# Splitting the expert stage's normalisation between ScalarE and GpSimd, and a new order of TensorE's work in the focal output stage

## The chip, the cores and the metric

The kernel runs on one core of a Trainium2 chip. Its time is the device time of one execution in microseconds (us). Below, PE is TensorE (PEld its weight loads), DVE is VectorE, ACT is ScalarE, POOL is GpSimd and SP is SyncE.

## The reference

Input x is 32 images of 56 x 56 pixels with 128 channels, all fp32. Two layers follow one another, and each has a spatial part and a part per token:

```
x = x + window_attention(ln(x))            # 7x7 windows, shifted, 4 heads
t = t + top2_of_8_experts(ln(t))           # router, softmax, two best experts mixed
x = x + focal_modulation(ln(x))            # depthwise convolutions 3, 5, 7, gates
t = t + batchnorm_recurrent(ln(t))         # y = sigmoid(bn(W x) + y V^T)
```

The focal part computes, from the context `ctx_all` that the convolutions made and the query `q`:

```
modulator = ctx_all @ Wh + bh
x_out = layernorm(q * modulator) * gamma + beta
x = x + (x_out @ Wp + bp)
```

## The kernel before

The kernel has six stages, one after the other, and each ends before the next begins. Each engine has its own instruction stream, and the streams meet in semaphores. `hold(engine, sem, value, ticks)` is a wait. An engine runs its stream in order, so whatever stands behind a wait on that engine waits too. Every stage runs its steps through `run_steps`: a few steps written out, a loop whose body holds several steps, and a few written out at the end.

**Expert stage** (`expert_stage`, 112 groups `n` of 7 tiles `t` of 128 tokens). For each group DVE computes mean and variance, POOL the reciprocal root (`scale`, L663 and L665), DVE the product of negated mean and root (`negate`, L768), and ACT the normalised tokens (`norm`, L708), one tile per instruction, two groups ahead of the group being mixed. PE transposes them (`turn`, L914), computes router logits (L922) and, for each tile, the outputs of the eight experts in two halves (L933). DVE scales and adds up four experts from PSUM (L826, L828) and adds the rest (`add_odd` L867, `add_others` L873); it also does the 15 routing steps of the next group in between. ACT scales the other four experts (`pick`, L727), and POOL adds these up pairwise (`pair` L671, `join` L679). PSUM and the small SBUF buffers are double, so each engine can be at most two tiles ahead of the next.

**Focal output stage** (`focal_output_stage`, 224 steps `n`, seven to an image, 14 in the body of the loop). The pieces of one step, by engine, in the order of each stream:

- PE: `project(n+1)` (L1920, L1921), `modulator(n+10)` (L1906), `gram_of(n-3)` (L1927), `turn_context(n+11)` (L1899)
- ACT: `context_out(n+11)` (L1731), `square(n+8)` (L1737), `norm_z(n-2)` (L1746)
- DVE: `residual(n)` (L1821), `y_mean(n+1)` (L1802), `negate(n-2)`, `y_mean_square(n+1)`, the variances, `x_parts(n)` (L1829), `gate(n+9)` (L1795), `x_statistics(n)` (L1835)
- POOL: `roots(n+1)` (L1707), `add_bias(n+2)` (L1699)

The waits that matter for the order are these. `turn_context(n)` writes the one PSUM bank `pt` and waits for `context_out(n-1)`. `modulator(n)` waits for `context_out(n)` and, as `pm` has two banks, for `gate(n-2)`. `gate(n)` waits for `modulator(n)`. `project(n)` waits for `residual(n-2)`, and at the first step of an image for the gates and squares of the whole image. `y_mean(n)` waits for `project(n)`. `gram_of(n)` waits for `norm_z(n)`. `norm_z(n)` waits for `negate(n)`.

Of the kernel before, what the change touches and what calls it, by code (L numbers as in the profile page):

```python
# [18 lines left out]
ALU = mybir.AluOpType  # L19
# [527 lines left out]
def expert_stage(nc, B, x1, router_w, router_b, expert_w, expert_b, erank, ident, x2):  # L547
# [12 lines left out]
    ROUTE_OPS = 15  # L560
    GAP_READY = 8

    U = 4
    S = Stage(nc, "moe")
    with S.ctx:
# [38 lines left out]
        x_in = S.sems("x_in", 4)  # L604
        stats_part, stats = S.sem("stats_part"), S.sem("stats")
        eps_added, rstd_done, normed = S.sem("eps_added"), S.sem("rstd_done"), S.sem("normed")
        nmean_done = S.sem("nmean_done")
        turned, xT_out = S.sems("turned", 2), S.sems("xT_out", 2)
        logits_made = S.sem("logits_made")
        routing = S.sem("routing")  # L610
# [41 lines left out]
        @block.gpsimd  # L652
        def _(pool):
            pool.memset(halfneg[:], -0.5).then_inc(filled, 1)
            pool.memset(xn[:], 1.0).then_inc(filled, 1)
            pool.wait_ge(filled, 2)

            def scale(n, first):
                a = n.slot(2)
                if first >= 2:  # L660
                    hold(pool, normed, n.val(T, -T), ticks)
                hold(pool, stats, n.val(1, 1), ticks)
                pool.tensor_scalar(rstd[:, a, :], mv[:, a, :, 1], EPS, None, ALU.add).then_inc(eps_added, 1)  # L663
                pool.wait_ge(eps_added, n.val(1, 1))
                pool.tensor_tensor(rstd[:, a, :], rstd[:, a, :], halfneg[:], ALU.pow).then_inc(rstd_done, 1)  # L665

            def pair(n, t, first):

                b = (n.off * T + t) % 2
                hold(pool, scaled_ready, n.val(T, t + 1), ticks)  # L670
                pool.tensor_tensor(paired[:, b, :, :], scaled[:, b, 0:2, :], scaled[:, b, 2:4, :], ALU.add)\  # L671
                    .then_inc(paired_ready, 1)

            def join(n, t, first):
                b = (n.off * T + t) % 2
                if first >= 1 or t >= 2:
                    hold(pool, mixed, n.val(T, t - 1), ticks)
                pool.wait_ge(paired_ready, n.val(T, t + 1))
                pool.tensor_tensor(others[:, b, :], paired[:, b, 0, :], paired[:, b, 1, :], ALU.add)\  # L679
                    .then_inc(others_ready, 1)  # L680

            def step(n, first, last):
                if first == 0:
                    for k in range(2):
                        scale(n + k, k)
                for t in range(T):
                    pair(n, t, first)
                    join(n, t, first)
                    if t == 0 and last < -2:
                        scale(n + 2, first + 2)  # L690

            run_steps(pool, N, U, step, 4)

        @block.scalar
        def _(act):
            def front(n, first):
                if first >= 1:
                    act.wait_ge(expert_done[0], n.val(T, -T))
                    act.sem_inc(ticks, 1)
                for b, (t0, t1) in enumerate(HALVES):  # L700
                    act.wait_ge(turned[b], n.val(1, 1))
                    act.activation(xnT[:, n.slot(2), t0:t1, :], px[:, b, 0:(t1 - t0) * P], ACT.Copy).then_inc(xT_out[b], 1)

            def norm(n, t):
                a = n.slot(2)
                if t == 0:
                    hold(act, nmean_done, n.val(1, 1), ticks)
                act.activation(xn[:, a, t, 0:C - 1], xin[:, n.slot(4), t, 0:C - 1], ACT.Identity,  # L708
                               bias=nmean[:, a, t:t + 1], scale=rstd[:, a, t:t + 1]).then_inc(normed, 1)

            def shares(n):
                act.wait_ge(routing, n.val(ROUTE_OPS, GAP_READY))
                act.activation(share[:, 0, :], gap[:], ACT.Sigmoid, scale=-1.0)
                act.activation(share[:, 1, :], gap[:], ACT.Sigmoid).then_inc(shares_ready, 1)

            def pick(n, t, first):

                b = (n.off * T + t) % 2
                if first >= 1 or t >= 2:
                    act.wait_ge(paired_ready, n.val(T, t - 1))  # L720
                    act.sem_inc(ticks, 1)
                if t == 0:
                    hold(act, routing, n.val(ROUTE_OPS, ROUTE_OPS), ticks)
                act.wait_ge(expert_done[1], n.val(T, t + 1))
                for e in range(4):
                    g = gate[:, n.slot(2), t, 4 + e:5 + e]
                    ins = act.activation(scaled[:, b, e, :], pe_out[:, b, 1, e * C:(e + 1) * C], ACT.Identity, scale=g)  # L727
                ins.then_inc(scaled_ready, 1)

            def step(n, first, last):  # L730
                if first == 0:
                    act.wait_ge(filled, 2)
                    for k in range(2):
                        for t in range(T):
                            norm(n + k, t)
                    front(n, 0)
                    shares(n)
                for t in range(T):
                    pick(n, t, first)
                    if last < -1:  # L740
                        if t == 0:
                            front(n + 1, first)
                        if t == 3:
                            shares(n + 1)
                    if t >= 3 and last < -2:
                        norm(n + 2, 2 * (t - 3))
                        if t < T - 1:
                            norm(n + 2, 2 * (t - 3) + 1)

            run_steps(act, N, U, step, 4)  # L750

        @block.vector
        def _(dve):
# [11 lines left out]
            def negate(n):  # L765
                a = n.slot(2)
                hold(dve, rstd_done, n.val(1, 1), ticks)
                dve.scalar_tensor_tensor(out=nmean[:, a, :], in0=mv[:, a, :, 0], scalar=-1.0, in1=rstd[:, a, :],  # L768
                                         op0=ALU.mult, op1=ALU.mult).then_inc(nmean_done, 1)

            def layer_stats_end(n):
# [103 lines left out]
            def step(n, first, last):  # L875
                if first == 0:
                    for k in range(3):
                        if k >= 1:
                            negate(n + k - 1)
                        if k == 2:  # L880
                            hold(dve, normed, n.val(T, T), ticks)
                        layer_stats(n + k, 0, T)
                        layer_stats_end(n + k)
                    for k in range(ROUTE_OPS):
                        route(n, k)
                more = last < -1
                for t in range(T):
                    mix(n, t, first, more)
                    if last < -2 and t == 2:
                        negate(n + 2)  # L890
                    if last < -3 and t == 5:
                        hold(dve, normed, n.val(T, 2 * T), ticks)
                        layer_stats(n + 3, 0, 4)
                    if last < -3 and t == 6:
                        layer_stats(n + 3, 4, T)
                if not more:
                    add_odd(n, T - 1)
                    add_others(n, T - 1)
                if last < -3:
                    layer_stats_end(n + 3)  # L900
# [4 lines left out]
        def _(pe):  # L905
            pe.wait_ge(const_in, CONSTS + BIASES)

            def turn(n, first):
                hold(pe, normed, n.val(T, T), ticks)
                for b, (t0, t1) in enumerate(HALVES):  # L910
                    if first >= 1:
                        pe.wait_ge(xT_out[b], n.val())
                    for t in range(t0, t1):
                        ins = pe.transpose(px[:, b, (t - t0) * P:(t - t0 + 1) * P], xn[:, n.slot(2), t, :], idn[:])  # L914
                    ins.then_inc(turned[b], 1)
# [651 lines left out]
def focal_output_stage(nc, B, ctx_all, q, x2, Wh, bh, gamma, beta, Wp, bp, ident, x3, gram):  # L1567
# [11 lines left out]
    with S.ctx:  # L1579
# [302 lines left out]
        def _(pe):  # L1882
# [48 lines left out]
            def step(n, first, last):  # L1931
                if first == 0:
                    for k in range(11):
                        turn_context(n + k, k)
                        if k:
                            modulator(n + k - 1, k - 1)
                    project(n, 0)
                if last < -1:
                    project(n + 1, first + 1)
                if last < -10:  # L1940
                    modulator(n + 10, first + 10)
                if first >= 3:
                    gram_of(n - 3, first - 3, last - 3)
                if last < -11:
                    turn_context(n + 11, first + 11)
                if last == -1:
                    for k in (2, 1, 0):
                        gram_of(n - k, first - k, last - k)
# [405 lines left out]
```

## Time and the profile before

| what | value |
|---|---|
| median of 3 runs | 9499.02 us (9495.3 to 9545.45) |
| profiled execution | 9545.45 us, its span 9543.7 us |
| granted TensorE clock over the span | 0.965 |
| expert stage | about 1890 to 3910 us of the span |
| focal output stage | about 6430 to 7670 us of the span |
| busy over the span | PE 88%, DVE 68%, POOL 55%, ACT 50% |

A busy share over the whole span mixes six stages with different limits, so each stage has to be read by itself. The granted clock is the share of TensorE's full clock (2.4 GHz) that the chip granted; 0.50 is 1.2 GHz.

### The profile page before, as it was taken

The page shows a single profiled execution, that of the slowest core. Times are in us where ns is not written, and L with a number is a line of the kernel's source. Part 1 is how long each engine was busy: PE and PEld are TensorE (multiplying, and loading weights), DVE is VectorE, ACT ScalarE, POOL GpSimd, SP SyncE. Part 2 cuts the span into 40 slices and gives each one's busy share as a digit, 9 for nine tenths or more (in the row PEclk, how much of TensorE's full clock was granted, in tenths as well). Part 3 has the DMA queues.
Part 4 walks back from the last instruction along what each step waited for, and adds up shares of the span by engine and source line. Part 5 has one row for each costly group of instructions (what it writes and reads, how often), then busy time and mean ns, then how long its engine had stood idle before and what let it go on. Part 6 is the DMA issues. An engine that isn't in the chain of part 4 may idle for free. (4 is left out here: it accounts for less than half of the span.)

```text
span 9543.7 us, 325583 instructions
## 1 busy us (share of the span) xinstructions
PE 8419.0 (88%) x109727; PEld 5278.6 (55%) x109727; DVE 6475.2 (68%) x21703; ACT 4774.4 (50%) x13237; POOL 5262.2 (55%) x6270
## 2 busy tenths in 40 slices
PE   7999999888888888688599999997888888888888
PEld 6777777644444444466355555546777755555554
DVE  8999999899999999778255555556777732222222
ACT  5666666566666666588233333334444533333333
POOL 8999999755555555677122222224555544444444
PEclk9999999999999999899799999998988989999999
DMA  1222222211111111488444444438777712222222
GB/s 52 56 56 56 56 56 56 58 47 53 53 51 52 53 51 55 126 265 275 154 148 168 150 151 164 149 112 177 176 170 175 163 50 57 56 56 56 56 56 53
DMA packets 798450, 960.01 MB, mean 101 GB/s; under 512 B 323882, under 2 KB 662635, under 8 KB 774380
## 3 DMA queue, kind: packets, MB, share of 16 engines
q1 hardware_dynamic: 798060, 956.25, 35.2%
q14 instruction: 322, 2.64, 0.1%
q8 instruction: 68, 1.11, 0.0%
HBM read 576.90 MB, written 455.45 MB: 108 GB/s over the span
## 5 line engine op out<-in xcount | busy, mean ns | idle before, releaser
L933 PE MATMUL moe_pe_out<-moe_we,moe_xnT 128*128 128x512 f32 x3136 | 1522.7, 617 | 244.1 <-DVE moe_acc L828 236.2
L1538 PE MATMUL conv_pc<-conv_c,conv_toep 128*128 128x432 f32 (+1 forms) x3584 | 1371.5, 535 | 0.0
L2100 ACT ACTIVATE rec_yT<-rec_ph 128x32 f32<-128x32 f32 x3136 | 620.1, 198 | 1240.9 <-PE rec_ph L2221 1240.9
L1400 POOL TENSOR_TENSOR conv_g<-conv_c,conv_gate 128x896 f32<-128x896 f32 x128 | 365.4, 2855 | 1473.1 <-DVE conv_out L1501 1371.0
L727 ACT ACTIVATE moe_scaled<-moe_pe_out,moe_gate 128x128 f32<-128x128 f32 x3136 | 893.5, 368 | 546.6 <-PE moe_pe_out L933 543.1
L933 PEld LDWEIGHTS moe_pe_out<-moe_we,moe_xnT 128*128 128x128 f32 x3136 | 550.2, 193 | 1046.1 <-issue 1046.1
L2221 PE MATMUL rec_ph<-rec_yT,rec_vt 128*32 128x32 f32 x25080 | 843.4, 207 | 196.0 <-ACT rec_yT L2100 121.2
L1538 PEld LDWEIGHTS conv_pc<-conv_c,conv_toep 128*128 128x128 f32 x3584 | 671.8, 190 | 602.8 <-issue 602.8
L2147 DVE COPY rec_xT<-rec_pin 128x512 f32<-128x512 f32 x196 | 135.6, 692 | 1241.0 <-PE rec_pin L2193 1241.0
L282 POOL TENSOR_SCALAR att_xn<-att_xin,att_mv,att_rstd 128x128 f32<-128x128 f32 x1024 | 900.0, 892 | 54.2 <-POOL att_rstd L278 54.2
L671 POOL TENSOR_TENSOR moe_paired<-moe_scaled 128x256 f32<-128x256 f32 x784 | 583.9, 745 | 574.4 <-ACT moe_scaled L727 526.3
L2221 PEld LDWEIGHTS rec_ph<-rec_yT,rec_vt 128*32 128x32 f32 x25080 | 495.3, 108 | 649.3 <-ACT rec_yT L2100 610.1
L2252 PE MATMUL rec_p_idle<-rec_idle_x,rec_idle_w 128*32 128x256 bf16 (+1 forms) x9408 | 718.2, 299 | 0.0
L1707 POOL TENSOR_TENSOR mod_rstd<-mod_var,mod_halfneg 112x8 f32<-112x8 f32 x226 | 372.3, 1647 | 539.8 <-DVE mod_var L1811 325.4
L2075 POOL TENSOR_SCALAR rec_xn<-rec_xin,rec_mv,rec_rstd 128x127 f32<-128x127 f32 x784 | 635.4, 825 | 41.5 <-POOL rec_rstd L2072 41.5
L1434 ACT ACTIVATE conv_c<-conv_pc,conv_gap 64x448 f32<-64x448 f32 x512 | 322.4, 630 | 633.4 <-PE conv_pc L1538 628.6
L1426 ACT ACTIVATE conv_c<-conv_pc,conv_gap 128x448 f32<-128x448 f32 x512 | 296.9, 631 | 484.7 <-PE conv_pc L1538 484.6
L2070 POOL TENSOR_SCALAR rec_rstd<-rec_mv 128x4 f32<-128x4 f32 x196 | 45.7, 233 | 892.7 <-DVE rec_mv L2142 863.4
L1538 PE MATMUL conv_pc<-conv_cin,conv_toep 128*128 128x448 f32 x1024 | 416.6, 548 | 102.7 <-DMA conv_toep<-rows_dram 100.1
L1920 PE MATMUL mod_pz<-mod_wpx,mod_yT 128*112 128x129 f32 x1792 | 408.6, 324 | 85.2 <-ACT mod_sq L1737 45.1
L679 POOL TENSOR_TENSOR moe_others<-moe_paired 128x128 f32<-128x128 f32 x784 | 365.6, 466 | 175.8 <-DVE moe_acc L873 135.2
L305 ACT ACTIVATE att_prT<-att_pb 128x512 f32<-128x512 f32 x512 | 299.0, 597 | 264.5 <-PE att_pb L494 264.1
(201 smaller groups left out, 20288.9 us busy)
## 6 DMA issues: line engine op xcount, KB each, us to landing
conv_toep<-rows_dram SPq DMA_DIRECT2D x32, 2304.0 KB, 14.0
c<-foc_cs SPq DMA_DIRECT2D x32, 1856.0 KB, 15.7
conv_cin<-c SPq DMA_DIRECT2D x32, 1856.0 KB, 9.1
ctx_all<-conv_out SPq DMA_DIRECT2D x32, 1792.0 KB, 6.6
att_xin<-x_windows SPq DMA_DIRECT2D x512, 98.0 KB
x<-att_x1s SPq DMA_DIRECT2D x1024, 49.0 KB
moe_xin<-x SPq DMA_DIRECT2D x112, 448.0 KB, 3.6
x<-moe_acc SPq DMA_DIRECT2D x112, 448.0 KB, 2.7
```

Of the source, the lines that this page charges most:

```text
L282: ins = pool.tensor_scalar(xn[:, a, t, :], xin[:, s, t, :], mv[:, a, t, 0:1], rstd[:, a, t:t + 1], ALU.subtract, ALU.mult)
L671: pool.tensor_tensor(paired[:, b, :, :], scaled[:, b, 0:2, :], scaled[:, b, 2:4, :], ALU.add)\
L679: pool.tensor_tensor(others[:, b, :], paired[:, b, 0, :], paired[:, b, 1, :], ALU.add)\
L727: ins = act.activation(scaled[:, b, e, :], pe_out[:, b, 1, e * C:(e + 1) * C], ACT.Identity, scale=g)
L933: pe.matmul(pe_out[:, b, half, :], xnT[:, n.slot(2), t, :], we[:, half * 4:half * 4 + 4, :].rearrange("d e c -> d (e c)"), start=True, sto ...
L1538: ins = pe.matmul(pc[k][:, half, 0:HALF * wide].rearrange("p (b i) -> p b i", i=wide)[:, :, i0:i1], w, tile[:, b, i0 + away:i1 + away], st ...
L1707: pool.tensor_tensor(rstd[:, n.slot(2), :], var[:, n.slot(2), :], halfneg[0:TOK, :], ALU.pow).then_inc(rstd_done, 1)
L1920: pe.matmul(pz[0:TOK, b, t, 0:C + 1], tile_of(yT, m, c, t), wpx[:], start=True, stop=True)
L2075: ins = pool.tensor_scalar(xn[:, a, t, 0:C - 1], xin[:, n.slot(4), t, 0:C - 1], mv[:, a, t, 0:1], rstd[:, a, t:t + 1], ALU.subtract, ALU.mult)
L2100: act.activation(yT[:, a, cs], ph[:, a, cs], ACT.Sigmoid).then_inc(moved, 1)
L2221: ins = pe.matmul(ph[r:r + 32, n.slot(2), cs], vt[:, r:r + 32], before, start=False, stop=True, skip_group_check=True)
L2252: pe.matmul(p_idle[r:r + 32, 0:384 if t >= 2 * SUB else 256], idle_w[:, r:r + 32], idle_x[:, 0:384 if t >= 2 * SUB else 256], start=True, ...
```

## The change

Two edits are made in two stages.

In the expert stage the normalised tokens of tiles 0 to 4 (`TP = 5`) are made by POOL with one `tensor_scalar` each (subtract the mean, multiply by the root), and ACT keeps tiles 5 and 6. POOL's five stand between `pair` and `join` of tiles 1 to 5. POOL also waits once per group for the transposes of the group before (`turned[1]`). `negate` works on two columns where it had seven. ACT's two come together after tile 4, and its `shares` moves from after tile 3 to after tile 2. PE's `turn` waits for both writers.

In the focal output stage PE's order within a step is changed: `modulator(n+10)` and `turn_context(n+11)` now stand ahead of `project(n+1)`.

```
+    TP = 5
...
-                    hold(pool, normed, n.val(T, -T), ticks)
+                    hold(pool, normed_act, n.val(1, -1), ticks)
...
+            def norm(n, t):
+                a = n.slot(2)
+                if t == 0:
+                    hold(pool, rstd_done, n.val(1, 1), ticks)
+                pool.tensor_scalar(xn[:, a, t, 0:C - 1], xin[:, n.slot(4), t, 0:C - 1], mv[:, a, t, 0:1],
+                                   rstd[:, a, t:t + 1], ALU.subtract, ALU.mult).then_inc(normed, 1)
...
                 for t in range(T):
                     pair(n, t, first)
+                    if 1 <= t <= TP and last < -2:
+                        norm(n + 2, t - 1)
                     join(n, t, first)
                     if t == 0 and last < -2:
                         scale(n + 2, first + 2)
+                        hold(pool, turned[1], n.val(1, 1), ticks)
...
-            def norm(n, t):
+            def norm(n):
                 a = n.slot(2)
-                if t == 0:
-                    hold(act, nmean_done, n.val(1, 1), ticks)
-                act.activation(xn[:, a, t, 0:C - 1], xin[:, n.slot(4), t, 0:C - 1], ACT.Identity,
-                               bias=nmean[:, a, t:t + 1], scale=rstd[:, a, t:t + 1]).then_inc(normed, 1)
+                hold(act, nmean_done, n.val(1, 1), ticks)
+                for t in range(TP, T):
+                    ins = act.activation(xn[:, a, t, 0:C - 1], xin[:, n.slot(4), t, 0:C - 1], ACT.Identity,
+                                         bias=nmean[:, a, t:t + 1], scale=rstd[:, a, t:t + 1])
+                ins.then_inc(normed_act, 1)
...
-                        if t == 3:
+                        if t == 2:
                             shares(n + 1)
-                    if t >= 3 and last < -2:
-                        norm(n + 2, 2 * (t - 3))
-                        if t < T - 1:
-                            norm(n + 2, 2 * (t - 3) + 1)
+                    if t == 4 and last < -2:
+                        norm(n + 2)
...
-                hold(pe, normed, n.val(T, T), ticks)
+                hold(pe, normed_act, n.val(1, 1), ticks)
+                pe.wait_ge(normed, n.val(TP, TP))
...
+                if last < -10:
+                    modulator(n + 10, first + 10)
+                if last < -11:
+                    turn_context(n + 11, first + 11)
                 if last < -1:
                     project(n + 1, first + 1)
-                if last < -10:
-                    modulator(n + 10, first + 10)
                 if first >= 3:
                     gram_of(n - 3, first - 3, last - 3)
-                if last < -11:
-                    turn_context(n + 11, first + 11)
```

## Rows read from the trace of the kernel before

**Rows 1.** Two stages: length, busy us (x instructions) of each engine, PEclk, DMA share, GB/s.

```profile
1890.00:3910.00 2020.00, 1741.04 (x5488) 825.55 (x5488) 1872.02 (x8066) 1305.26 (x4369) 1154.08 (x1795) 0.97 0.16 52
6430.00:7670.00 1240.00, 1028.36 (x6724) 860.81 (x6724) 899.22 (x4487) 572.70 (x1345) 650.93 (x456) 0.87 0.76 168
```

**Rows 2.** Timeline of PE, one focal step: start us, us, instruction, [idle before].

```profile
6802.21 0.62 PE L1899 MATMUL mod_pt<-mod_idn,mod_cin 112*128 112x112 f32 x4
6802.67 0.39 PE L1920 MATMUL mod_pz<-mod_wpx,mod_yT 128*112 128x129 f32 x2
...
6804.14 0.27 PE L1921 MATMUL mod_pz<-mod_mean,mod_sq 128*112 128x1 f32 x2
6804.27 1.00 PE L1906 MATMUL mod_pm<-mod_cT,mod_wh 128*128 128x448 f32 x2
6805.73 1.13 PE L1927 MATMUL mod_pg<-mod_z 112*128 112x129 f32 x8 [0.47 <-ACT mod_z L1746]
6806.70 0.62 PE L1899 MATMUL mod_pt<-mod_idn,mod_cin 112*128 112x112 f32 x4
```

**Rows 3.** Timeline of ACT in the same step.

```profile
6803.04 0.54 ACT L1731 ACTIVATE mod_cT<-mod_pt 128x448 f32<-128x448 f32 x1 [1.94 <-PE mod_pt L1899]
...
6803.95 1.64 ACT L1746 ACTIVATE mod_z<-mod_xin,mod_nmean,mod_rstd 112x128 f32<-112x128 f32 x4
```

**Rows 4.** Timeline of DVE: a gate in that step; mean and gate of another.

```profile
6801.90 1.06 DVE L1795 SCALAR_TENSOR_TENSOR mod_yT<-mod_pm,mod_hcol,mod_qT 128x224 f32<-128x224 f32 x3
...
7173.13 0.16 DVE L1802 COPY mod_mean_y<-mod_pz 112x4 f32<-112x4 f32 x1 [1.02 <-PE mod_pz L1921]
...
7174.86 1.06 DVE L1795 SCALAR_TENSOR_TENSOR mod_yT<-mod_pm,mod_hcol,mod_qT 128x224 f32<-128x224 f32 x3
```

**Rows 5.** Timeline of PE in a stretch at granted clock 0.50.

```profile
7464.30 0.75 PE L1920 MATMUL mod_pz<-mod_wpx,mod_yT 128*112 128x129 f32 x2
...
7466.72 1.84 PE L1906 MATMUL mod_pm<-mod_cT,mod_wh 128*128 128x448 f32 x2
7468.35 1.93 PE L1927 MATMUL mod_pg<-mod_z 112*128 112x129 f32 x8
7470.07 0.95 PE L1899 MATMUL mod_pt<-mod_idn,mod_cin 112*128 112x112 f32 x4
7470.82 0.43 PE L1920 MATMUL mod_pz<-mod_wpx,mod_yT 128*112 128x129 f32 x2
```

**Rows 6.** Stretches in the focal output stage, columns as in the first group.

```profile
7307.10:7313.90 6.80, 4.15 (x31) 3.28 (x30) 0.93 (x4) 3.55 (x8) 0.43 (x1) 1.00 1.09 169
7313.90:7320.70 6.80, 6.46 (x26) 5.67 (x27) 6.70 (x37) 1.65 (x4) 4.69 (x4) 0.50 0.91 279
...
7348.00:7378.80 30.80, 26.48 (x200) 22.08 (x199) 24.71 (x124) 17.80 (x42) 17.70 (x13) 1.00 0.79 186
```

**Rows 7.** Waits, 6550 to 7600 us: total us, times, longest; and line L1920.

```profile
DVE mod_xin L1821 <- issue: 76.9, 12, 7.0
...
L1920 PEld LDWEIGHTS mod_pz<-mod_wpx,mod_yT x1792: 172/178/312, 6493.1 to 7655.1; 128*112 128x112 f32 x200
```

**Rows 8.** Groups by line: xcount | busy us, mean ns of one | idle before.

```profile
L2075 POOL TENSOR_SCALAR rec_xn<-rec_xin,rec_mv,rec_rstd 128x127 f32<-128x127 f32 x784 | 635.4, 825 | 41.5 <-POOL rec_rstd L2072 41.5
...
L873 DVE TENSOR_TENSOR moe_acc<-moe_acc,moe_others 128x128 f32<-128x128 f32 x784 | 336.3, 429 | 0.1
...
L867 DVE TENSOR_TENSOR moe_acc<-moe_acc,moe_odd 128x128 f32<-128x128 f32 x784 | 254.0, 324 | 0.2
```

**Rows 9.** Timelines of POOL and of DVE in the attention stage.

```profile
1002.43 3.52 POOL L282 TENSOR_SCALAR att_xn<-att_xin,att_mv,att_rstd 128x128 f32<-128x128 f32 x4 [0.21 <-POOL att_rstd L278]
1006.03 1.28 POOL L287 TENSOR_TENSOR att_xin<-att_xin,att_bproj 128x512 f32<-128x512 f32 x1
...
1003.53 0.98 DVE L394 TENSOR_TENSOR att_sc<-att_sc,att_mx 128x784 f32<-128x784 f32 x1
...
1006.98 1.16 DVE L404 TENSOR_TENSOR att_pr<-att_pr,att_rs 128x784 f32<-128x784 f32 x1
```

More of the change, by code:

```diff
@@ L606, in expert_stage @@
         eps_added, rstd_done, normed = S.sem("eps_added"), S.sem("rstd_done"), S.sem("normed")
-        nmean_done = S.sem("nmean_done")
+        nmean_done, normed_act = S.sem("nmean_done"), S.sem("normed_act")
         turned, xT_out = S.sems("turned", 2), S.sems("xT_out", 2)
@@ L685, in step @@
                         scale(n + k, k)
+                        for t in range(TP):
+                            norm(n + k, t)
                 for t in range(T):
                     pair(n, t, first)
+                    if 1 <= t <= TP and last < -2:
+                        norm(n + 2, t - 1)
                     join(n, t, first)
@@ L732, in step @@
                     act.wait_ge(filled, 2)
-                    for k in range(2):
-                        for t in range(T):
-                            norm(n + k, t)
+                    norm(n)
+                    norm(n + 1)
                     front(n, 0)
@@ L767, in negate @@
                 hold(dve, rstd_done, n.val(1, 1), ticks)
-                dve.scalar_tensor_tensor(out=nmean[:, a, :], in0=mv[:, a, :, 0], scalar=-1.0, in1=rstd[:, a, :],
+                dve.scalar_tensor_tensor(out=nmean[:, a, TP:T], in0=mv[:, a, TP:T, 0], scalar=-1.0, in1=rstd[:, a, TP:T],
                                          op0=ALU.mult, op1=ALU.mult).then_inc(nmean_done, 1)
@@ L880, in step @@
                         if k == 2:
-                            hold(dve, normed, n.val(T, T), ticks)
+                            hold(dve, normed, n.val(TP, TP), ticks)
                         layer_stats(n + k, 0, T)
@@ L891, in step @@
                     if last < -3 and t == 5:
-                        hold(dve, normed, n.val(T, 2 * T), ticks)
+                        hold(dve, normed, n.val(TP, 2 * TP), ticks)
                         layer_stats(n + 3, 0, 4)
```

## The prediction

> **What bounds the kernel now.** I read the busy time of each engine by stage first, because the change touches two of six stages and a busy share over the whole span says nothing about either. In the expert stage DVE is busy 1872 of 2020 us, 93%, and POOL 1154 us, 57% [rows 1]. That stage goes at DVE's pace. In the focal output stage no engine is near full: PE 1028, DVE 899, POOL 651 and ACT 573 of 1240 us, at a granted clock of 0.87 [rows 1]. A stage like that is held by a loop of waits between engines, so I read its timeline next, engine by engine, for one step.
>
> The loop can be closed in the rows. PE's `turn_context` starts at 6802.21; ACT's copy of it starts at 6803.04, and ACT's `norm_z` ends at 6803.95 + 1.64 = 6805.59 [rows 3]; PE's `gram_of`, which had waited 0.47 us for it, starts at 6805.73; the next `turn_context` starts at 6806.70 [rows 2]. From 6802.21 to 6806.70 is 4.49 us, one step. So ACT and PE hold each other: ACT's copy waits for PE's transposes, and these stand in PE's order behind a `gram_of` that waits for ACT. PE does `project` and `modulator` in the meantime.
>
> From the first `project` at 6493.1 to the last at 7655.1 [rows 7] there are 1162 us for 224 steps, 5.19 each. The difference to 4.49 is pauses at the turn of the loop (DVE stood still 12 times, 76.9 us together, 6.4 each [rows 7]), at the first step of an image, and PE at half clock behind them.
>
> **The focal output stage, step by step.** The edit removes nothing and adds nothing; it only moves two pieces of PE's order ahead of `project`. `turn_context(n+11)` no longer stands behind `gram_of(n-3)`, so the loop above is cut. But `modulator(n+10)` brings its own wait to the front: it needs `gate(n+8)`, since `pm` has two banks. Queued behind it on PE are now `turn_context`, `project(n+1)` and `gram_of`, and for `project(n+1)` waits DVE's `y_mean(n+1)`, which stands in DVE's order ahead of `gate(n+9)`. That closes a new loop that turns once per step: `gate(n+8)`, `modulator(n+10)`, `turn_context(n+11)`, `project(n+1)`, `y_mean(n+1)`, `gate(n+9)`. Before, `project(n+1)` stood ahead of the modulator and did not wait for that gate: in the rows `gate(n+8)` ends at 6801.90 + 1.06 = 6802.96, after `project(n+1)` has begun at 6802.67, and the modulator comes only at 6804.27 [rows 2, 4].
>
> The length of the loop at full clock, in us:
> - hand over from DVE to PE, 0.14 (as from ACT's 6805.59 to PE's 6805.73 [rows 2, 3]);
> - `modulator`, 0.82, half of the 7466.72 to 7468.35 that it held PE at granted clock 0.50 [rows 5];
> - `turn_context`, 0.46, from 6802.21 to 6802.67 [rows 2];
> - `project`, 1.74, from 6802.67 to 6804.14 + 0.27 [rows 2];
> - hand over to DVE, 0.14;
> - DVE from the start of `y_mean` at 7173.13 to the end of the gate at 7174.86 + 1.06, 2.79 [rows 4].
>
> The sum is 6.09 where the step is 4.49 now. At half clock the PE terms are 1.63, 0.75 (7470.07 to 7470.82), and for `project` three tiles from 7464.30 to 7466.72, so 3.23 for four, and 0.14 for its tail [rows 5]: 0.14 + 1.63 + 0.75 + 3.37 + 0.14 + 2.79 = 8.82.
>
> Which clock will hold? PE's work in a step at full clock is 0.82 + 0.46 + 1.60 (from 6802.67 to 6804.27) + 0.97 (from 6805.73 to 6806.70) = 3.85 of 6.09 us, 63%. Before, a stretch at full clock in which PE was busy 4.15 of 6.80 us, 61%, was followed by one at half clock; one with 26.48 of 30.80 us, 86%, went on at full clock for its whole length [rows 6]. So full clock at 63% should not last. At half clock PE's work is 1.63 + 0.75 + 3.23 + 1.72 (7468.35 to 7470.07) = 7.33 of 8.82, 83%, and a half-clock stretch with PE busy 6.46 of 6.80 us gave way to the full clock [rows 5, 6]. I take it to alternate, equal times at each level: 2 / (1/6.09 + 1/8.82) = 7.20 us a step. The bounds are 6.09 and 8.82.
>
> In the new loop DVE is idle 0.14 + 0.82 + 0.46 + 1.74 + 0.14 = 3.30 us between gate and `y_mean`, less some 1.5 us for `x_statistics` and `residual` that fall there. These 1.8 us cover part of the 6.4 us that DVE stands still at a turn of the loop; 4.6 stay, for 14 turns 64 us. The other pauses, about 110 of the 155 us now above 4.49 a step, are waits for squares and stores that are done long before in a slower step, and I count them at nothing; their cover is the longer step. The stage then takes 224 x 7.20 + 64 = 1677 us against 1162, 515 more. At full clock throughout it is 224 x 6.09 + 64 = 1428, 266 more; at half clock 224 x 8.82 + 64 = 2040, 878 more.
>
> **The expert stage, step by step.** DVE, which sets the pace, keeps all its instructions: `negate` is one instruction for two columns as for seven. So nothing is gained on the path. ACT loses 5 of 7 normalisations a group, and is not what DVE waits for. POOL gains 5 x 112 = 560. Their form stands in the recurrent stage, subtract and multiply on 128 x 127, 825 ns each [rows 8]: 462 us more, so POOL is busy 1616 of 2020, 80%. Queued behind each on POOL are `join` and the next `pair`; for `join` waits DVE's `add_others` a tile later. POOL's five fit beside the rest in a tile, so I count these delays at nothing; the cover is the room of about one tile that the double buffers give, and if it is gone POOL's excess comes on the path. `shares` after tile 2 makes ACT wait for DVE's routing before tile 3, but the two normalisations that stood there are gone; nothing. `turned[1]` is signalled about a tile before POOL comes to it; nothing.
>
> What can cost is a hold between POOL and DVE. In the attention stage DVE's L404 (128x784, two SBUF inputs) began at 1006.98, inside POOL's two-input addition of 1006.03 to 1007.31, and took 1.16 us; L394 of the same size began at 1003.53, 0.2 to 0.3 us into the second of POOL's four normalisations, and took 0.98 [rows 9]. In the expert stage L873 takes 429 ns where its twin L867 takes 324 [rows 8]: POOL's additions hold it. By these rows a normalisation holds DVE for its first 0.3 us at most. DVE has 24 instructions with two SBUF inputs a group, 2688 in all; POOL would be in such a first part 560 x 0.3 / 2020 = 8.3% of the time, and the mean rest is 0.15 us: 2688 x 0.083 x 0.15 = 33 us. I take that value. The lower end is a gain, if the additions fall elsewhere and L873 comes down to 324: 784 x 0.105 = 82 us.
>
> The Trainium skill says otherwise (page "SBUF — State Buffer", section "SBUF: two separate sides"): the port pair shared by the two engines is an exclusive lock, and whichever starts first, the GpSimd instruction or the VectorE one with two SBUF inputs, has it for its whole length. By that rule L394 would have been held, and here it was not. By the whole length the sum is 2688 x (462 / 2020) x 0.41 = 252 us instead of 33; that is a rival below.
>
> **The sum.** 515 + 33 = 548. Against the profiled execution's own 9545 that is 10093. That execution was the slowest of the three; against the median, 9499 + 548 = 10047.
>
> **Rivals.**
> - The gate loop does not bind (faster). If DVE had its gate 1.6 us before PE asks for it, cutting the old loop would leave DVE's own work, 899 / 224 = 4.0 us a step against 4.49: 110 us less, 9499 - 110 + 33 = 9422. For it speaks that the old loop is really cut; against it that the gate ended 0.3 us after the step of PE had begun [rows 2, 4]. Chance 8%.
> - The clock stays full: 9499 + 266 + 33 = 9798. For it: only a short stretch shows the fall. Chance 18%.
> - The clock stays at half nearly always: 9499 + 878 + 33 = 10410. For it: PE is less busy than anywhere in the stage now. Chance 8%.
> - Normalisations hold DVE for their whole length: 9499 + 515 + 252 = 10266. The later start of `join` would come on top. Against it L394 [rows 9]. Chance 8%.
> - The change does nothing that can be measured, since pauses swallow the loop: 9499 to 9530. Chance 4%.
>
> **How the numbers follow.** The forecast has 54%: 10047 us, its own range 9955 to 10153 (a third of the time at half clock, 6.79 us a step, or two thirds, 7.67 us). The range of 8 in 10 reaches down to a full clock with the expert stage's gain, 9499 + 266 - 82 = 9683, and up to the half clock's 10410. A measurement of this kernel tells 0.5%, 47 us, from no change. Faster 8%, same 4%, slower 88%.
>
> **What would show it.** In the profile after, between `gate` and `modulator`: L1906 waits for DVE's L1795 at nearly every step, 1.5 to 2.2 us each, some 400 us together; L1802 waits for L1921; the waits of L1927 for ACT are gone; the stage's granted clock is near 0.75 and its length near 1750 us. In the expert stage a POOL group of 560 at about 825 ns, L708 down to 224, L873 within 0.05 us of 429 ns, the stage within 2% of 2020 us. I am wrong if L1906 shows no wait for L1795; if the focal step is under 6 us; if the granted clock there stays above 0.9; or if the expert stage moves by over 100 us.

## The result and the profile after

The changed kernel takes 10207.59 us (median of 4 runs, 10199.72 to 10211.29) against 9499.18 us (median of 4) for the kernel before: a ratio of 1.0734, 95% interval 1.0705 to 1.0763. Its profiled execution took 10199.94 us at a granted clock of 0.91.

The two stages touched, first by stage (length, busy us of PE, PEld, DVE, ACT and POOL with instructions, PEclk, DMA share, GB/s); these answer to [rows 1]:

```profile
1840.00:3858.00 2018.00, 1791.75 (x5488) 819.50 (x5488) 1860.20 (x8066) 1088.17 (x3809) 1609.75 (x2354) 0.96 0.16 52
6392.00:8326.00 1934.00, 1445.45 (x6724) 1203.98 (x6724) 895.97 (x4484) 595.24 (x1345) 650.10 (x456) 0.62 0.48 107
```

The expert stage is as long as before (2022 us between the same two points), with 455 us more work on POOL and 217 less on ACT. The focal output stage is 1934 us where it was 1234. DVE and POOL do the same work in it as before; PE's busy time is up from 1028 to 1445 us with the same 6724 instructions, since its clock is 0.62 instead of 0.87. So 700 us of the 708 are in this stage. (The profiled execution of the kernel before was itself 46 us above the median; 43 of them lie in the attention stage, 1878 us there and 1835 us after, with the same code.)

What the engines waited for in the focal output stage (total us, times, longest), where the line numbers are those of the changed file:

```profile
POOL mod_rstd L1719 <- DVE mod_var L1823: 1130.0, 199, 9.8
DVE mod_mean_y L1814 <- PE mod_pz L1933: 779.4, 187, 4.9
...
PE mod_pm L1918 <- DVE mod_yT L1807: 410.4, 198, 6.5
```

The modulator (L1918) now waits for a gate (L1807) at nearly every step, and the mean of y (L1814) waits for `project` (L1933). That is the loop. In the kernel before, PE's waits for the gate (L1906 for L1795) made 2.7 us in all; here they make 447.7 over the whole stage. One turn of it, from DVE's timeline:

```profile
6911.35 0.16 DVE L1814 COPY mod_mean_y<-mod_pz 112x4 f32<-112x4 f32 x1 [3.89 <-PE mod_pz L1933]
...
6913.01 1.04 DVE L1807 SCALAR_TENSOR_TENSOR mod_yT<-mod_pm,mod_hcol,mod_qT 128x224 f32<-128x224 f32 x3
...
6920.22 0.16 DVE L1814 COPY mod_mean_y<-mod_pz 112x4 f32<-112x4 f32 x1 [4.76 <-PE mod_pz L1933]
```

and from PE's for the same turn:

```profile
6914.44 1.83 PE L1918 MATMUL mod_pm<-mod_cT,mod_wh 128*128 128x448 f32 x2 [2.24 <-DVE mod_yT L1807]
6916.07 0.95 PE L1911 MATMUL mod_pt<-mod_idn,mod_cin 112*128 112x112 f32 x4
6916.81 0.64 PE L1932 MATMUL mod_pz<-mod_wpx,mod_yT 128*112 128x129 f32 x2
...
6919.67 0.40 PE L1933 MATMUL mod_pz<-mod_mean,mod_sq 128*112 128x1 f32 x2
6919.93 2.07 PE L1939 MATMUL mod_pg<-mod_z 112*128 112x129 f32 x8
```

Follow it: the gate ends at 6914.05, the modulator starts at 6914.44, the transposes at 6916.07, `project` runs from 6916.81 to 6920.07, the mean starts at 6920.22. From mean to mean it is 8.87 us, with all three of PE's pieces at half clock; the sum ahead of the run said 8.82.

The clock, in three stretches that follow each other (columns as in the first rows of this section):

```profile
6862.30:6876.00 13.70, 11.27 (x44) 9.18 (x44) 5.76 (x30) 3.58 (x8) 4.50 (x4) 0.50 0.89 210
6876.00:6879.40 3.40, 2.03 (x19) 1.84 (x17) 2.12 (x11) 1.66 (x5) 1.15 (x1) 1.00 0.00 0
6879.40:6893.00 13.60, 11.41 (x44) 9.32 (x45) 5.88 (x31) 3.73 (x9) 4.61 (x4) 0.50 0.79 163
```

At full clock PE was busy 2.03 of 3.40 us, and the clock fell again; at half clock 11.3 of 13.7 us, and it rose. It does alternate, but not in equal parts.

### The profile page after: what moved, and what is told of

The parts are those of the page before. It is cut to its first block and busy times, and to the rows that moved or that the text cites. A ratio compares the mean times of both kernels' runs of the same rounds, so it can differ in the third digit from the quotient of the medians.

```text
span 10198.2 us, 326079 instructions
## 1 busy us (share of the span) xinstructions
PE 8869.0 (87%) x109727; PEld 5616.9 (55%) x109727; DVE 6418.7 (63%) x21703; ACT 4565.8 (45%) x12677; POOL 5604.3 (55%) x6830
## 5 line engine op out<-in xcount | busy, mean ns | idle before, releaser
L945 PE MATMUL moe_pe_out<-moe_we,moe_xnT 128*128 128x512 f32 x3136 | 1573.8, 625 | 188.9 <-DVE moe_acc L839 147.9
L282 POOL TENSOR_SCALAR att_xn<-att_xin,att_mv,att_rstd 128x128 f32<-128x128 f32 x1024 | 869.7, 860 | 54.3 <-POOL att_rstd L278 54.3
L1918 PE MATMUL mod_pm<-mod_cT,mod_wh 128*128 128x448 f32 x448 | 389.5, 971 | 447.7 <-DVE mod_yT L1807 447.7
L679 POOL TENSOR_TENSOR moe_paired<-moe_scaled 128x256 f32<-128x256 f32 x784 | 596.7, 761 | 216.4 <-ACT moe_scaled L741 216.0
L1758 ACT ACTIVATE mod_z<-mod_xin,mod_nmean,mod_rstd 112x128 f32<-112x128 f32 x896 | 368.8, 482 | 523.6 <-DVE mod_nmean L1859 488.5
L1814 DVE COPY mod_mean_y<-mod_pz 112x4 f32<-112x4 f32 x224 | 36.2, 162 | 838.1 <-PE mod_pz L1933 838.1
L1932 PE MATMUL mod_pz<-mod_wpx,mod_yT 128*112 128x129 f32 x1792 | 558.1, 411 | 0.0
```

Of the source, the lines that this page charges most:

```text
L282: ins = pool.tensor_scalar(xn[:, a, t, :], xin[:, s, t, :], mv[:, a, t, 0:1], rstd[:, a, t:t + 1], ALU.subtract, ALU.mult)
L945: pe.matmul(pe_out[:, b, half, :], xnT[:, n.slot(2), t, :], we[:, half * 4:half * 4 + 4, :].rearrange("d e c -> d (e c)"), start=True, sto ...
L1918: pe.matmul(pm[:, n.slot(2), 0:COLS8], wh[:], cT[:, n.slot(2), :], start=True, stop=True).then_inc(modulated, 1)
L1932: pe.matmul(pz[0:TOK, b, t, 0:C + 1], tile_of(yT, m, c, t), wpx[:], start=True, stop=True)
```

## The experiments

Ten kernels ran. All are the kernel before with one thing edited, unless it is said otherwise.

**One edit at a time.** The change taken apart: `e1_expert_only` has the edit in the expert stage, `e2_order_only` the new order on PE.

> Only the edit in the expert stage; PE's order in the focal output stage is that of before. Theory (the gate loop of the focal output stage is the whole cost): 9499 us within 30, expert stage about 2010 us, focal output stage about 1165 us from the first project to the last. Rival (GpSimd's normalisations hold VectorE or delay its sums): 9600 to 9750 us, with the expert stage 100 to 250 us longer.

> Only the new order of PE in the focal output stage; the expert stage is that of before. Theory (gate loop): all of the loss is here, 10200 us within 30, granted clock of the stage near 0.62, PE waits for the gate of DVE about 450 us. Rival (the two edits share the cost): 9950 to 10100 us.

Measured: the expert edit alone 9497.47 us, ratio 0.9994 (0.9981 to 1.0008). The order alone 10229.76 us, ratio 1.0766 (1.0733 to 1.0799). So the whole cost is the order's. The stage of the first, and that of the second:

```profile
1837.00:3854.00 2017.00, 1791.69 (x5488) 819.75 (x5488) 1859.52 (x8066) 1090.82 (x3809) 1607.41 (x2354) 0.96 0.16 52
```

```profile
6398.00:8328.00 1930.00, 1441.76 (x6724) 1201.13 (x6724) 895.75 (x4484) 595.25 (x1345) 649.54 (x456) 0.63 0.49 107
```

**The same order with an older gate.** This is the run that separates the loop from the places of the pieces. Only the index of the modulator differs from the change's order (and with it the steps written out at the start, which make one modulator fewer):

```
-                if last < -10:
-                    modulator(n + 10, first + 10)
+                if last < -9:
+                    modulator(n + 9, first + 9)
                 if last < -11:
                     turn_context(n + 11, first + 11)
                 if last < -1:
                     project(n + 1, first + 1)
```

> PE's order as in the change (modulator, transposes, project, gram), but the modulator is that of n+9 where it was n+10, so it waits for gate(n+7), one step of VectorE older. The expert stage is that of before. Theory (the cost is the one-step loop through the gate, not the place of the pieces): the loop now spans two steps, some 3.2 us each, and binds no more; TensorE's and ScalarE's loop is cut too, so 9400 to 9500 us. Rival (the new places cost by themselves, whatever gate is waited for): 9700 us or more.

Measured: 9383.27 us, ratio 0.9898 (0.9871 to 0.9925). With the gate one step older the change's order is 1.0% faster than the kernel before, and 17 us under the range given. PE's timeline shows why; a step takes 3.78 us, from 6902.55 to 6906.33, and PE waits for nothing in it. (The older index also lets the modulator take an older copy of ACT's. That copy was not the wait: in the turn shown above of the changed kernel, ACT's copy (L1743, 6909.28, 0.54 us) had ended long before the modulator at 6914.44.) The step:

```profile
6902.55 0.92 PE L1906 MATMUL mod_pm<-mod_cT,mod_wh 128*128 128x448 f32 x2
6903.31 0.61 PE L1899 MATMUL mod_pt<-mod_idn,mod_cin 112*128 112x112 f32 x4
6903.75 0.39 PE L1920 MATMUL mod_pz<-mod_wpx,mod_yT 128*112 128x129 f32 x2
...
6905.35 1.14 PE L1927 MATMUL mod_pg<-mod_z 112*128 112x129 f32 x8
6906.33 0.92 PE L1906 MATMUL mod_pm<-mod_cT,mod_wh 128*128 128x448 f32 x2
```

**The modulator alone, and the transposes alone.** In `e3_modulator_first` PE's order is modulator, project, gram, transposes. In `e6_turn_early` it is

```
                 if last < -1:
                     project(n + 1, first + 1)
                 if last < -10:
                     modulator(n + 10, first + 10)
+                if last < -11:
+                    turn_context(n + 11, first + 11)
                 if first >= 3:
                     gram_of(n - 3, first - 3, last - 3)
-                if last < -11:
-                    turn_context(n + 11, first + 11)
```

and in `e7_turn_first` transposes, project, modulator, gram.

> Order of PE: modulator(n+10), project(n+1), gram_of(n-3), turn_context(n+11). Only the modulator is moved. Theory (gate loop): the loop stays without the transposes, 6.09 - 0.46 = 5.63 us at full clock and 8.82 - 0.75 = 8.07 at half; at the clock seen after the change some 7.3 us a step, 9950 to 10100 us. Rival (what costs is that the transposes stand ahead of project and gram): 9499 us within 50.

> Order of PE: project(n+1), modulator(n+10), turn_context(n+11), gram_of(n-3): the transposes ahead of gram_of alone, the modulator where it was. Theory (before, TensorE and ScalarE hold each other through gram_of at 4.49 us a step, and the change would have won had it left the modulator alone): the step falls to 4.0 to 4.3 us, 9400 to 9460 us. Rival (before, something else sets the step, a transfer or VectorE): 9499 us within 25.

> Order of PE: turn_context(n+11), project(n+1), modulator(n+10), gram_of(n-3): the transposes ahead of project, the modulator behind it. Theory: no gate stands ahead of project, so as the run with the transposes ahead of gram_of alone, 9400 to 9480 us. Rival (transposes ahead of project are part of the cost): 9560 us or more.

Measured: modulator first 10129.88 us, ratio 1.0653 (1.0625 to 1.0682), just above what was expected. Transposes ahead of gram 9348.44 us, ratio 0.9845 (0.9829 to 0.9862), a little under the range given. Transposes first 9379.5 us, ratio 0.9875 (0.9858 to 0.9893), also under its range. So moving the transposes wins, and moving the modulator to the head of the step loses it all. But in the first of the three a second loop shows beside the gate's, which I had left out: the transposes stand last, so the modulator, now at the head of the next step, waits for ACT's copy of them. One turn of it on PE, then what the modulator waited for from 6500 to 8200 us:

```profile
6905.04 0.95 PE L1899 MATMUL mod_pt<-mod_idn,mod_cin 112*128 112x112 f32 x4
6906.89 1.83 PE L1906 MATMUL mod_pm<-mod_cT,mod_wh 128*128 128x448 f32 x2 [0.89 <-ACT mod_cT L1731]
```

```profile
PE mod_pm L1906 <- DVE mod_yT L1795: 149.5, 61, 9.2
PE mod_pm L1906 <- ACT mod_cT L1731: 133.0, 147, 1.0
```

So in 147 of 208 waits the copy came last, and the gate in 61. A step at half clock takes about 8.44 us from mean to mean, where the gate's loop without the transposes would be 8.87 - 0.74 = 8.13. This run therefore shows that a modulator at the head of the step is costly, but not that the gate's loop alone makes it so; the older gate and PE's waits after the change show that.

The stages of the older gate, of transposes ahead of gram, and of transposes first:

```profile
6390.00:7504.00 1114.00, 957.48 (x6724) 841.42 (x6724) 871.01 (x4484) 598.77 (x1345) 651.31 (x456) 0.90 0.84 186
```

```profile
6391.00:7478.00 1087.00, 955.59 (x6724) 837.91 (x6724) 871.80 (x4484) 574.31 (x1345) 650.79 (x456) 0.90 0.86 190
```

```profile
6394.00:7505.00 1111.00, 958.13 (x6724) 847.69 (x6724) 873.76 (x4484) 598.92 (x1345) 650.73 (x456) 0.90 0.84 186
```

At 1087 us the stage takes 4.85 us a step over its whole length, although a step with no pause is near 3.8. What the rest waits for (transfers at a DMA share of 0.86, the turns of the loop, half clock behind both) was not taken apart.

**PE kept busy in its wait.** The change's order, and behind `gram_of`:

```
+                if first >= 3:
+                    for k in range(6):
+                        pe.matmul(pg[:, 2 * C:3 * C], wp[:], wh[:], start=False, stop=False, skip_group_check=True)
```

> The new order, and behind gram_of six more fp32 matmuls of 128 columns into unused columns of the Gram matrix's bank, whose result nobody reads, so that PE is busy in what was its wait. Theory (the loop is 6.09 us at full clock, and half clock adds the rest): granted clock of the stage above 0.9, 9740 to 9830 us although PE does more. Rival (the loop is longer for another reason than the clock): 10200 us or more, up to 10540 if the added work lies on the path.

Measured: 9845.81 us, ratio 1.0363 (1.0332 to 1.0394), 384 us less than the same order without them, for 2652 matmuls more in the trace (it shows two for each of the six in a step). The stage, then PE's timeline of one step of it, then DVE's:

```profile
6398.00:7949.00 1551.00, 1247.23 (x9376) 1117.88 (x9376) 895.35 (x4484) 595.58 (x1345) 649.99 (x456) 0.94 0.61 134
```

```profile
6903.74 0.99 PE L1906 MATMUL mod_pm<-mod_cT,mod_wh 128*128 128x448 f32 x2 [0.91 <-DVE mod_yT L1795]
6904.57 0.61 PE L1899 MATMUL mod_pt<-mod_idn,mod_cin 112*128 112x112 f32 x4
...
6907.59 1.50 PE L1948 MATMUL mod_pg<-mod_wh,mod_wp 128*128 128x128 f32 x12
6910.01 0.99 PE L1906 MATMUL mod_pm<-mod_cT,mod_wh 128*128 128x448 f32 x2 [0.92 <-DVE mod_yT L1795]
```

```profile
6906.90 0.16 DVE L1802 COPY mod_mean_y<-mod_pz 112x4 f32<-112x4 f32 x1 [2.16 <-PE mod_pz L1921]
...
6908.57 1.04 DVE L1795 SCALAR_TENSOR_TENSOR mod_yT<-mod_pm,mod_hcol,mod_qT 128x224 f32<-128x224 f32 x3
```

At full clock the loop is 6.27 us (6903.74 to 6910.01) where the sum had 6.09. The gate ends at 6909.61 and the modulator starts at 6910.01: that hand over is 0.40 us, not 0.14. So the cost splits: about 342 us over the kernel before is the loop at nearly full clock, and 384 us more is what half clock adds. The run came out 16 us above the range given.

**POOL's load doubled.** The change's expert edit alone, with each of POOL's normalisations also written into a tile that nobody reads.

> The edit in the expert stage alone, with each of GpSimd's normalisations done a second time into a tile that nobody reads. It adds some 486 us to GpSimd's 1614 busy of 2010. Theory (the edit cost nothing because GpSimd had room beside VectorE): GpSimd, 2100 us busy and more with its gaps, becomes the bound, 9600 to 9750 us. Rival (GpSimd is nowhere near the path, its busy time overstated): within 20 us of 9497.

Measured: 9701.87 us, ratio 1.0229 (1.0197 to 1.0260). The stage, and two of its waits:

```profile
1840.00:4065.00 2225.00, 1813.87 (x5488) 799.95 (x5488) 1962.25 (x8066) 1087.19 (x3809) 2060.91 (x2914) 0.97 0.14 47
```

```profile
ACT moe_scaled L744 <- POOL moe_paired L682: 208.1, 117, 1.9
...
DVE moe_acc L887 <- POOL moe_others L690: 95.9, 143, 0.8
```

POOL at 2061 of 2225 us is the busiest engine, and ACT and DVE wait for its sums, which they do not after the change. DVE's own busy time is up by 103 us as well (1859.52 to 1962.25), so not all that was lost need be POOL's queue; this was not taken apart. The edit was free because POOL had room, and the room was not endless: it took the first 455 us for nothing, and 453 us more than in `e1_expert_only` made the stage 208 us longer.

**Toward a faster version.** `e9_both` is the expert edit with the transposes ahead of gram and the modulator where it was; `e10_project_first_older_gate` is that order with modulator(n+9) and the expert stage of before.

> The change's edit in the expert stage together with the order project(n+1), modulator(n+10), turn_context(n+11), gram_of(n-3). Theory (the expert edit is neutral, the transposes ahead of gram_of gain 145 us): 9350 us within 20. Rival (less work on ScalarE helps once the other stage is shorter, or GpSimd's load hurts): outside that by 30 us or more.

> Order project(n+1), modulator(n+9), turn_context(n+11), gram_of(n-3), the expert stage of before. Theory (with project ahead no gate holds PE any more, so an older gate gains nothing): within 20 us of 9348. Rival (the modulator still waits for gate(n+8) at some steps and that costs): 9300 to 9325 us.

Measured: 9359.47 us, ratio 0.9845 (0.9831 to 0.9858), and 9350.45 us, ratio 0.9832 (0.9818 to 0.9845). Neither can be told from moving the transposes alone. No version measured better than the smallest edit, `turn_context` ahead of `gram_of`: 1.5% less time than the kernel before and 8.4% less than the change.

## Why the prediction was right, and what it mis-sized

- **The old loop** of ACT and PE through `gram_of`, 4.49 us. Right: cutting it alone (`e6_turn_early`) gave 147 us.
- **The new loop** through gate, modulator, transposes, project and mean. Right, and shown by an older gate, which takes the whole cost away with the same order, and by the transposes moved first without the modulator, which cost nothing. The modulator moved alone brings most of the cost back, but by a mixture of this loop and the one through ACT's copy, which the forecast did not have.
- **Its length.** 6.09 and 8.82 were forecast; 6.27 at full clock and 8.87 at half were measured. The term that was off is the hand over from DVE to PE: 0.40 us for 0.14. I had taken it from a `gram_of` that waits for ACT. DVE's part was 0.08 us shorter than forecast, and at half clock `project` was 0.11 shorter, so part of the error cancelled.
- **The clock.** That it would fall was right. The term that was mis-sized is the share: equal times at each level were assumed, with no row behind it, for a clock near 0.75 and a stage near 1750 us. The stage's granted clock was 0.62, that is 0.76 of the time at half, and its length 1934. The stage's step by that share is 1 / (0.24 / 6.09 + 0.76 / 8.82) = 7.96 us where 7.20 was forecast: 171 us more. With the measured 6.27 and 8.87 it is 8.07, 23 us more. The forecast's 1677 us and these 194 make 1871; from the first `project` at 6449 to the last at 8310 were 1861. That these agree to 10 us is in part luck, as the next point says.
- **The small terms of the stage.** 64 us were added for 14 turns of the loop, though the rows show 12 pauses. After the change twelve steps stand out, 11.8 us from mean to mean where the average is 8.34, so some 41 us. The last nine steps have no modulator and so no gate loop; they take 5.0 us each, and were counted as full ones. The other pauses of the stage before are given as 110 of 155 us; with 77 at the turns the rows leave 78. They were counted at nothing, so the sum does not change.
- **The expert stage.** 33 us were forecast, and the stage did not get longer (2022 to 2018 us). The holds that the 33 stood for were there, 15.5 us of them by the last section, but DVE was held less elsewhere. POOL's form cost 868 ns where 825 was read off the recurrent stage. The forecast that the longer order on ACT costs nothing held as well, though ACT's wait for the routing grew from 112 to 351 us.
- **The rivals.** "The gate loop does not bind" fell with the modulator's 410 us of waits. "The clock stays full" and "nearly always half" were the two ends, 9798 and 10410, and the truth lay between, nearer the second. "Normalisations hold DVE for their whole length" (252 us) fell with the expert edit's ratio of 0.9994. "Nothing that can be measured" fell with 1.0734.
- **The sum.** 548 us were forecast, 708 measured. The forecast's own narrow range, to 10153, was missed by 55 us; the wide one, up to 10410, held. So the loop and the direction were foreseen for the right reason, and its price was set too low by the clock's share.

The rule of the Trainium skill weighed ahead of the run (page "SBUF — State Buffer", section "SBUF: two separate sides", an exclusive lock for the whole instruction) can be looked at in the place itself. POOL and DVE in the expert stage after:

```profile
2848.95 0.85 POOL L672 TENSOR_SCALAR moe_xn<-moe_xin,moe_mv,moe_rstd 128x127 f32<-128x127 f32 x1
...
2850.19 0.72 POOL L679 TENSOR_TENSOR moe_paired<-moe_scaled 128x256 f32<-128x256 f32 x1
```

```profile
2849.30 0.28 DVE L884 TENSOR_TENSOR moe_acc<-moe_acc,moe_others 128x128 f32<-128x128 f32 x1
...
2850.28 0.79 DVE L878 TENSOR_TENSOR moe_acc<-moe_acc,moe_odd 128x128 f32<-128x128 f32 x1
```

L884 began 0.35 us into a normalisation and took 0.28 us, its time when alone. L878, of the same size, began 0.09 us into POOL's two-input addition and took 0.79 us, to about the end of that addition. For the addition the trace agrees with the rule; for the one-input normalisation it does not.

## What to carry to other kernels

In an engine's in-order stream a piece brings its waits with it. Before moving one forward, write down for each piece it passes who waits for that piece, and follow the waits until they come back to the one moved; count how many steps the circle spans. If it comes back within one step, and takes longer than any engine's own work in a step, its length is the new step, whatever the busy shares say; one index of distance in that circle was worth 846 us here (10229.76 to 9383.27). And where a new wait leaves TensorE idle, price it at both clock levels; here 0.76 of the stage went at the slower one.

## What the runs showed of the hardware that was not expected

- A GpSimd instruction with one SBUF input (868 ns, 128x127) holds VectorE's two-input instructions only at its beginning. After the change 708 of VectorE's 2688 such instructions began while a normalisation was running, and together they took 15.5 us more than the shortest of their kinds; 13.4 of these fell on the 221 that began in its first 0.3 us. The 753 that began during the pairwise additions (L679) took 216 us more.
- All holds together stayed the same, 286 us before and 278 us after, although POOL was busy 455 us more. They moved: L873 (L884 after) went from 429 ns to 397 [rows 8] and L867 (L878 after) from 324 to 411, together 42 us more, and the routing steps were held 50 us less. These sums are of every such instruction's time above the shortest of its kind.
- Doing useless matmuls in a wait made this stage 379 us shorter (1930 to 1551): at a granted clock of 0.94 instead of 0.63 the useful ones were done sooner, and the useless ones fitted into what was left of the wait.
